# A later wait in the score visit, and loops of four tiles instead of eight

**Profile.** One profiled execution on the slowest core, in us unless ns is written; L12 is line 12 of the kernel. 1 busy time (PEld: TensorE's weight loads), 2 busy tenths in 40 slices (PEclk: granted clock), 3 DMA queues, 4 the chain that ended last, 5 costly groups with the idle time before them and its releaser, 6 DMA issues. The chain is left out here.

```text
span 1723.4 us, 75980 instructions
## 1 busy us (share of the span) xinstructions
PE 1468.4 (85%) x27803; PEld 1212.3 (70%) x27804; DVE 1116.7 (65%) x3445; ACT 1028.9 (60%) x2819; POOL 755.4 (44%) x2066
## 2 busy tenths in 40 slices
PE   6997688888888999998888888888888888399997
PEld 4775577777775444447777777677777777299997
DVE  5887566565566888876666666667667666444443
ACT  6996465555566787776665556556666666223332
POOL 3552233333333334334333334345767666634443
PEclk9998699999999999999999999999999999699999
DMA  7990000000000000000000000011111111268774
GB/s 199 403 398 19 12 18 16 16 16 16 16 15 4 0 0 0 0 0 3 5 4 4 4 4 4 23 24 27 36 37 38 37 36 35 70 190 231 234 232 151
DMA packets 85370, 111.07 MB, mean 64 GB/s; under 512 B 33682, under 2 KB 62501, under 8 KB 85102
## 3 DMA queue, kind: packets, MB, share of 16 engines
q1 hardware_dynamic: 80494, 98.01, 18.2%
q0 software_dynamic: 4320, 8.53, 1.4%
q10 hardware_dynamic: 288, 0.50, 0.1%
HBM read 63.34 MB, written 44.12 MB: 62 GB/s over the span
## 5 line engine op out<-in xcount | busy, mean ns | idle before, releaser
L950 POOL TENSOR_TENSOR sx_km<-sx_kt,const_sb 128x128 f32<-128x128 f32 x384 | 146.4, 401 | 520.8 <-ACT sx_kt L1015 395.6
L989 ACT ACTIVATE sx_pt<-sx_ps_s 128x512 f32<-128x512 f32 x384 | 228.7, 597 | 242.8 <-PE sx_ps_s L1123 192.5
L806 DVE TENSOR_REDUCE sx_mx<-sx_ps_s 128x8 f32<-128x512 f32 x384 | 250.4, 687 | 67.3 <-PE sx_ps_s L1123 63.6
L415 DVE TENSOR_SCALAR sx_xn<-x_sb,sx_ln_mv,sx_ln_r 128x128 f32 (+1 forms) x192 | 66.7, 347 | 271.3 <-POOL sx_ln_r L973 271.3
L1107 PE MATMUL sx_ps_s<-sx_km,sx_qm 32*128 32x128 f32 x3072 | 147.1, 308 | 97.2 <-ACT sx_xct L1030 55.6
L1107 PEld LDWEIGHTS sx_ps_s<-sx_km,sx_qm 32*128 32x128 f32 x3072 | 110.1, 195 | 127.8 <-issue 118.2
L828 DVE RECIPROCAL sx_rden<-sx_ps_o 128x128 f32<-128x128 f32 x192 | 180.8, 942 | 9.6 <-PE sx_ps_o L1142 9.5
L1383 PE MATMUL sx_ps_s<-w1t,ffn_xdt 128*128 128x512 f32 x384 | 175.3, 592 | 0.0
L1034 ACT ACTIVATE sx_qm<-sx_ps_j,sx_qb,const_sb 128x128 f32<-128x128 f32 x384 | 153.8, 456 | 0.0
L1137 PE MATMUL sx_ps_o<-sx_pt,sx_vz 128*32 128x64 f32 x6144 | 129.0, 226 | 1.6 <-issue 1.0
L1115 PE MATMUL sx_ps_s<-sx_qm,sx_km 32*128 32x128 f32 x3072 | 128.2, 282 | 0.0
(11 more groups left out here) (249 smaller groups left out, 3707.9 us busy)
## 6 DMA issues: line engine op xcount, KB each, us to landing
exp_w1b<-in_L_ffn_w_dram SPq DMA_DIRECT2D x71, 512.0 KB, 3.8
x_sorted<-no_row SPq DMA_DIRECT2D x1, 34320.0 KB, 95.4
sx_cn<-in_ctx_dram SPq DMA_DIRECT2D x128, 64.0 KB
exp_xg<-x_sorted SPq DMA_DIRECT2D x71, 66.0 KB, 2.6
sx_mi<-in_mask_BxSxS_ik_dram SPq DMA_DIRECT2D x128, 32.0 KB
out_dram<-exp_y,exp_token POOLq DMA_INDIRECT x71
x_sorted<-x_sb,place POOLq DMA_INDIRECT x64, 2.4
x_sb<-in_x_dram SPq DMA_DIRECT2D x1, 512.0 KB, 5.1
```

The costliest lines, as they stand in the source:

```text
L806: nc.vector.tensor_reduce(mx[:, 2 * hf:2 * hf + 2, 0:4], ps_s[:, 2 * hf:2 * hf + 2, 0:256].rearrange("p j (c x) -> p j c x", x=S), axis=AX ...
L950: last = nc.gpsimd.tensor_tensor(km[(r + 1) % RING][:, b, :, :], kt[:, b, :].unsqueeze(1).broadcast_to([P, NPQ, S]), kmask.unsqueeze(2).br ...
L989: nc.scalar.activation(pt[r % 2][:, 2 * hf:2 * hf + 2, :, :, :].rearrange("p j b h q -> p j (b h q)"), ps_s[:, 2 * hf:2 * hf + 2, 256:512] ...
```

**Old kernel.**

| | before |
|---|---|
| median of 3 runs | 1719.52 us (1718.94 to 1730.08) |
| the profiled execution's own time | 1725.17 us |
| its span in the trace | 1723.4 us |
| PE (TensorE matmul) busy | 1468.4 us, 85% |
| DVE (VectorE) busy | 1116.7 us, 65% |
| ACT (ScalarE) busy | 1028.9 us, 60% |
| POOL (GpSimd) busy | 755.4 us, 44% |
| instructions fetched (q8) | 223 packets, 3.65 MB |

**Reference program.**

```python
q = (query @ Wq.T + bq)   # 16 heads of 8 channels; k and v alike
scores = einsum('bhqd,bhkd->bhqk', q, k) / sqrt(8)
attn = softmax(scores, axis=-1)
out = einsum('bhqk,bhkd->bhqd', attn, v)
x = x + out @ Wo.T + bo
```

**Patch.** The visit's wait for ScalarE's copy of the maxima moves from the top of the visit to just ahead of its third set of matmuls. The loops of the first two segments hold `RING` (4) tiles instead of `GROUP` (8), on all engines: the first goes from 7 turns of eight to 14 of four, the second from 6 turns and 6 single tiles to 13 turns and 2 single tiles.

```diff
             def loop(first, end, seg):
-                turns = (end - first) // GROUP
+                turns = (end - first) // RING
                 with eng.Fori(0, turns) as turn:
-                    for u in range(GROUP):
-                        body(turn * GROUP + (first + u), (first + u) % GROUP, None, seg, None)
-                some(first + GROUP * turns, end, (0, nt) if seg == 0 else (nt, total))
+                    for u in range(RING):
+                        body(turn * RING + (first + u), (first + u) % RING, None, seg, None)
+                some(first + RING * turns, end, (0, nt) if seg == 0 else (nt, total))
...
                         wait(pe, s["max_done"], 2 * t + 6)
-                    if old:
-                        pe.wait_ge(s["xct_sb"], copies(t - 1, seg, span))
                     if new or old:
                         wait(pe, s["exp_done"], 2 * t + 4)
...
                                     start=b == 0 and not new and not old_mask, stop=False)
+                        pe.wait_ge(s["xct_sb"], copies(t - 1, seg, span))
                         for b in range(2):
                             for j in range(4):
                                 rows = slice(QUARTER * j, QUARTER * j + QUARTER)
```

**Predicted.** The prediction took TensorE to pace the two looped stretches, with stops read as code loading at the jump back. From 1719.5 us it took 61 us for shorter loops and 29 us for the moved wait: about 1630 us, range 1595 to 1685.

**After the run.** The edit saved 6.8% of the run time.

The changed kernel takes 1605.18 us (median of 4 runs, 1603.85 to 1607.62) against 1721.97 us before (4 runs): a ratio of 0.932, 95% interval 0.928 to 0.935, or 117 us less. The forecast was 1630 us in 1595 to 1685 us.

What follows compares the result with a forecast made beforehand.

Steps and rivals of the forecast that it cites:

- the second term: Score visits: moving the copy wait saves 0.3 us in each of about 97 ordinary tiles, 29 us.
- the first term: Two looped segments: loops of four tiles save 4.7 us in each of 13 turns, about 61 us.
- Do four tiles stay?: Looped segments: half the body, about 80 KB, stays on the engine; otherwise 27 turns each pay 4.7 us, about 1756 us.
- The price of a turn: TensorE, each of 13 turns: 3.0 + 0.8 + 1.5 us lost, less 0.6 us hidden copy wait: 4.7 us.
- slow tile: Tile behind a stop at the jump: 6.16 us from visit to visit instead of 4.65 us, counted as 1.5 us.
- hidden copy wait: Visits at a jump back: the stop hides 0.6 us of copy wait, subtracted from each turn's loss.
- The copy wait: Top of ordinary score visits: moving it removes 0.6 us a visit, of which half was counted, 29 us over 97 tiles.
- counting half: Ordinary visits: late maxima would make their transpose hold TensorE back some 0.3 us, leaving half of the 0.6 us gain.
- The third segment, counted as nothing: Third segment: visits start on masks and other waits, so no gain was counted from moving the copy wait.

**Why the prediction was right.**

It forecast 1630 us from two gains: 61 us from the shorter loops, as 4.7 us in each of 13 turns, and 29 us from the later wait. Direction and both mechanisms held. The time fell by 117 us, because the second term was too small; inside the first term the sizes were off and cancelled in part, and that was luck.

**The main cause.** The kernel got faster for two separate reasons, both on TensorE. First, the body of eight tiles had to be loaded again at every jump back, about 149 KB a turn (118 packets of 16.4 KB fewer for 13 turns); TensorE stood for 3 to 4 us and then mostly ran part of a tile at half clock (granted clock 0.50 behind the stop at 299.75 us). Four tiles stay on the engine: no code packet moves while the loops run, and a jump costs 0.4 us. Shortening TensorE's loop alone, with the wait already moved, brings 66.3 us (1671.45 to 1605.11 us). Second, the score visit no longer waits at its top for a copy that only its third set needs: 54.5 us (1659.63 to 1605.11 us, loops of four on TensorE in both).

**Do four tiles stay?** This was the step with most at stake: read from GB/s that fell to 0 in the middle's loop of short tiles, with 1756 us as the price of being wrong. They do stay. The Trainium skill, "Runtime: NRT & Kernel Launch", section "Instruction fetch mechanics", gives TensorE an instruction buffer of 128 KiB and says that a taken branch whose target lies outside the current window of two 16 KiB pages must fetch the target page before execution can go on. The runs agree with the fetch and with the 128 KiB, and not with a window of two pages: a body that loads 149 KB a turn is loaded again at each turn, and half of it, about 74 KB by estimate, is held. Where between the two the limit lies wasn't tried.

**The price of a turn.** Predicted: 3.0 us at the jump, 0.8 us in the projections and 1.5 us of slow tile, less 0.6 us of copy wait hidden in the stop, 4.7 us in each of 13 turns or 61 us. Measured: 66.3 us with the wait moved, 5.1 us a turn, and 74.6 us with the wait left at the top (1734.27 to 1659.63 us). The rows behind the prediction came from four turns of the first loop, and the whole trace differs from them. It has 11 stops at a jump, not 13, since the first pass of a loop needs none. They are 2.8 to 4.2 us long. The tile behind a stop took 5.3 to 7.5 us (ordinary ones took 4.65 us in the first loop and 4.33 us in the second), and the stop in the projections came in four turns only. Taken as what the two visits around a jump last beyond two ordinary ones, a jump cost about 5.4 us (an estimate from the starts of the visits), 59 us for the 11: fewer jumps at a higher price make the predicted sum again. What shorter loops gave beyond that isn't placed. The hidden copy wait is real: with loops of four alone every one of 32 visits waits for the copy, also those at a jump. Left out was what a jump still costs, about 0.35 us (3.1 us in 9 stops).

**The copy wait, where the sum went wrong.** The prediction took 0.6 us a visit and counted half, since the maxima, late from VectorE, would hold their own transpose back by 0.3 us. That wait does appear, on the transpose and for VectorE's reduction, but it is about 0.1 us a tile in the first segment (3.7 us over 36 tiles). There a tile went from 4.64 us with loops of four alone to 4.19 us in the changed kernel, 0.45 us of the 0.58 us that each visit had waited. In the second segment the copy wait was only 0.38 us a visit. This is its line with loops of four alone, 850 to 1000 us:

```profile
PE sx_ps_s L1107 <- ACT sx_xct L1030: 13.4, 35, 0.5
```

And this is the transpose's line in the changed kernel, 800 to 950 us:

```profile
PEld sx_ps_m L1194 <- DVE sx_mx L806: 6.0, 18, 0.4
```

A tile went from 4.38 to 4.20 us there, 0.18 us of the 0.38 us. So counting half fits the second segment and was too little for the first. The first two segments gave 40.6 us (26.9 and 13.7) in place of 29.

**The third segment, counted as nothing.** There the profile named the masks' and `sx_qm`'s waits, and the prediction took that at its word. The moved wait gave 12.3 us there (356.0 to 343.7 us). Of the 25.6 us that TensorE waited ahead of its mask matmuls by the name of `sx_qm`, 22.3 us vanished when the wait for the copy left that place; the visit needs the `sx_qm` of an earlier pass, and ScalarE writes the copy right before the next `sx_qm`. The name was that of the neighbour.

**What stays open.** The middle took 243.7 us in the changed kernel and 242.5 us with the loops of four alone, against 240.6 or 240.7 us before and in the three other kernels; no run looked for the reason. How much of the cost of a loop that isn't held belongs to the jump and how much to loading on the way is only bounded: with the wait moved, twelve tiles a turn took 1654.76 us and eight 1671.45 us. The two parts measured from the kernel before come to 137.5 us where both together bring 129.2 us, and nothing on record accounts for the difference.

**What to carry to other kernels.**

A wait on "issue" that comes once a turn, with instruction packets moving all through a loop, suggests that the body is too long to be held: here a shorter body removed the stop, and more turns cost little (0.4 us a jump against 3 to 4 us). Look at every turn before pricing one: here the first four were not like the rest. Put a wait right ahead of the first instruction that needs it, and look then for the next one in line: of the copy wait that was taken away, about a quarter came back in the first segment and half in the second. Where an instruction waits for several semaphores, check the named releaser against what the program really needs at that point before a stretch is counted as unaffected.

**What the runs showed that was not expected.**

- The stop at a jump was not of one length within one kernel. Before, it was 2.8 to 3.1 us in the four turns of the first loop in which the projections just ahead had also stopped (0.6 to 0.9 us), and 4.1 to 4.2 us in the two in which they had not: 3.7 to 4.2 us together, in each of the six. In the second loop, without a stop in the projections, it was 3.5 to 3.9 us.
- Code that runs straight on seems to have stopped TensorE as well: with loops of twelve, up to 1 us at a place that moves on by about a matmul from tile to tile, 4.2 us in 150 us.
- After a stop of 3 to 4 us TensorE mostly ran for some us at half clock, but not always from the first matmul on. With the wait moved and loops of eight, the set behind the 4.04 us stop took 0.73 us, and the clock granted was 0.50 from 293.50 to 296.50 us, one us later. In the 150 us of the first segment the mean granted clock was 0.93 before and 1.00 after, with no change to the matmuls themselves.
